# A two-layer graph network on one core: the last contraction in passes of 512 columns instead of 258

## The chip, the cores and the metric

The kernel runs on one core of a Trainium2 chip. The metric is the device time of one execution in microseconds. The engines are TensorE (PE, with its weight loads shown as PEld), VectorE (DVE), ScalarE (ACT), GpSimd (POOL) and SyncE (SP, which only issues transfers here).

## The reference

Two graph layers for 64 graphs of 128 nodes with 128 features. The second layer makes a vector for each pair of nodes, normalises it and sums over the neighbours with the weights of the adjacency matrix; nearly all the work is there.

```python
# layer 0
A_hat = A + eye(N);  d = (sum(A_hat, -1) + 1e-6) ** -0.5
x = layernorm(x + relu((d * A_hat * d) @ x @ W.T + b))
# layer 1, for every pair (i, j) of nodes
hi, hj = x @ W1[:128], x @ W1[128:]
h = relu(hi[:, :, None, :] + hj[:, None, :, :] + b1)   # b, i, j, 128
y = layernorm(h @ W2 + b2) * gamma + beta
out = einsum('bij,bijh->bih', adj, y)
x = layernorm(x + out)
```

## The kernel before

Everything is fp32. A graph is called a batch in the code; the loop runs over 64 of them. Within a batch the nodes j are grouped into 32 groups of four (UNITS), and two groups are a pair, so there are 16 pairs. A unit is the 128 x 128 slab of h for one node.

For each pair, VectorE (`half_units`, L426) and ScalarE (L632, L637, L645) make the eight slabs of h, two of each group of four on either engine. For the pairs in SUMMED, GpSimd first adds u and v for ScalarE's four slabs (`add_uv`, L336), and ScalarE then applies the relu to all four in one instruction (`summed_units`, L637); of such a pair ScalarE also takes over one of VectorE's slabs (`unit_of_vector`, L632). GATE says behind which pair of VectorE each sum of GpSimd starts. TensorE multiplies the slabs with the centred second weight (`products`, L773) into one of three places in PSUM (`ring`), in column strips of 32, four of them side by side. ScalarE copies the pair's result to SBUF (`move_a`, L654, into `a`), where two nodes' values alternate, and VectorE takes mean and variance with one instruction for two nodes (`take_stats`, L434, into `st`). The units run three pairs ahead of the products, the statistics one pair behind.

Twice a batch, with 16 groups each, the variances become weights: GpSimd (`raw_variance`, `variance`), ScalarE (L675, L680: logarithm and exponential) and GpSimd again (`newton`, `weights`, L302 to L318), whose product with the adjacency is written into `z`, a band in which a window of 32 columns holds the weights of two nodes at the right place and zeros beside them. TensorE then contracts `a` with those windows into `contr` (`contract_half`, L789). Half 0 of a batch stands behind pair 14, half 1 behind pair 7 of the next batch. A matmul of it takes two nodes: 2 x 129 columns, the 129th being a one, so that the sum of the weights comes out as well. Of each row of `contr` only one of the two blocks of 129 is wanted; VectorE reads both with masks behind pair 11 (`pick_even`, `pick_odd`, L464, L468), adds the bias by the sum of the weights (`sum_row`, L473), takes the mean away (`level`, L478) and scales (L482). GpSimd adds this to the residual (`combine`, L350), VectorE and GpSimd normalise, and SyncE stores.

Layer 0 of the next batch runs on the same engines in between: small matmuls into `misc`, a single bank of PSUM (L758: `support` behind pair 3, `linear` behind 5, `transpose_x1` behind 9, `project` behind 11), each of 4 matmuls. The trace shows each fp32 matmul as two halves. The order on each engine is the order of the code; semaphores tie the engines together.

Of the kernel before, what the change touches and what calls it, by code (L numbers as in the profile page):

```python
# [5 lines left out]
def gnn_two_layer_kernel(nc: bass.Bass, x, adj, adj_t, w0_t, b0, w1, b1, w2, b2, gamma, beta, ident_in, diag4_in, out):  # L6
    fp32 = mybir.dt.float32
    ALU = mybir.AluOpType
# [17 lines left out]

    SUMMED = (8, 9, 11, 13, 15, 3)

    GATE = (5, 6, 9, 11, 13, 1)
    SUMBUF = 3  # L30
    RING = 3
# [6 lines left out]
    ZW = 32  # L38
    ZP = ZW - 2
    EPS = 1e-5  # L40
# [9 lines left out]
    with ctx:  # L50
        def sb(name, shape):
            return ctx.enter_context(nc.sbuf_tensor(name, shape, fp32))
# [28 lines left out]
        b2c = sb("b2c", [N, HID])  # L81
        parity = sb("parity", [N, 2])
        acc = sb("acc", [N, 2, HID + 1])
        accb = sb("accb", [N, HID])
# [22 lines left out]

        a = sb("a", [N, 2 * GROUPS, 2 * (HID + 1)])
        st = sb("st", [N, N, 3])
# [5 lines left out]
        nw = sb("nw", [N, 4, HALFN])  # L115
        z = sb("z", [N, ZP + ZW * (N // 2)])
        accsum = sb("accsum", [N, 2])
# [27 lines left out]
        nw_w = sem("nw_w")  # L145
        w_ready = sem("w_ready")
        contracted = sem("contracted")

# [23 lines left out]
        u_late = sem("u_late")  # L172
        uv_late = sem("uv_late")

        picking = sem("picking")
# [82 lines left out]
        def _(gp):  # L258
# [4 lines left out]
            gp.memset(z[:, :], 0.0).then_inc(filled, 1)  # L263
            gp.memset(a[:, :, 2 * HID:2 * HID + 2], 1.0).then_inc(filled, 1)
            gp.wait_ge(filled, N_FILLED)
# [42 lines left out]
            def weights(s, half, at):  # L308
                k = half_no(s, half)
                C = HALF // COLG  # L310
                n0 = half * C * UNITS
                adj_v = adjt[:, ds(at, 1), :].rearrange("p o (q r) -> p (o q) r", q=COLG)[:, :, n0:n0 + C * UNITS]
                gp.tensor_tensor(nw[:, 3, :].rearrange("p (c q e) -> p q c e", q=COLG, e=UNITS), adj_v.rearrange("p q (c e) -> p q c e", e=UNITS),  # L313
                                 y0[:, :].rearrange("p (c q e) -> p q c e", q=COLG, e=UNITS), ALU.mult).then_inc(nw_w, 1)
                gp.wait_ge(nw_w, k)
                gp.wait_ge(nw_c, k)
                z_v = z[:, ZW * half * HALFN // 2:ZW * (half + 1) * HALFN // 2].rearrange("p (u r) -> p u r", r=ZW)[:, :, ZP:ZW]
                gp.tensor_tensor(z_v, nw[:, 3, :].rearrange("p (u r) -> p u r", r=2), nw[:, 2, :].rearrange("p (u r) -> p u r", r=2), ALU.mult).then_inc(w_ready, 1)  # L318

            def add_uv(s, n, first):  # L320
                p = SUMMED[n]
                before = SUMMED[n - SUMBUF]
                b = s + 1 if n == len(SUMMED) - 1 else s
                late = int(p >= EARLY)
                gp.wait_ge(u_late if late else u_early, b)
                gp.wait_ge(uv_late if late else uv_early, b)

                if n >= SUMBUF:
                    gp.wait_ge(h_act, (s - 1) * PAIRS + (before + 1))
                elif not first:  # L330
                    gp.wait_ge(h_act, ((s - 1) if n == SUMBUF - 1 else (s - 2)) * PAIRS + (before + 1))

# [32 lines left out]
            def iteration(s, first, last):  # L365
# [54 lines left out]
        def _(ve):  # L420
# [9 lines left out]
            def take_stats(p, part):  # L430

                g, b = 2 * p + part // 2, part % 2
                n0 = UNITS * g + 2 * b
                last = ve.bn_stats(st[:, n0:n0 + 2, :].rearrange("p e c -> p (e c)"), a[:, 2 * g + b, 0:2 * HID])  # L434
                if part == 3:
                    last.then_inc(a_stat, 1)
# [24 lines left out]

            def pick_even(s):
                ve.wait_ge(contracted, half_no(s, 1))
                ve.tensor_scalar(acc[:, 0, :], contr[:, 0:HID + 1], parity[:, 0:1], None, ALU.mult).then_inc(picking, 1)  # L464

            def pick_odd(s):
                ve.wait_ge(picking, s)
                ve.scalar_tensor_tensor(acc[:, 1, :], contr[:, HID + 1:2 * HID + 2], parity[:, 1:2], acc[:, 0, :], ALU.mult, ALU.add).then_inc(picked, 1)  # L468

            def sum_row(s):  # L470

                ve.wait_ge(picked, s)
                ve.scalar_tensor_tensor(accb[:, :], b2c[:, :], acc[:, 1, HID:HID + 1], acc[:, 1, 0:HID], ALU.mult, ALU.add,  # L473
                                        accum_out=accsum[:, 0:1]).then_inc(acc_sum, 1)
# [17 lines left out]
            def iteration(s, first, last):  # L492
# [3 lines left out]
                for p in range(PAIRS):  # L496
# [32 lines left out]
                    if p > 0 or not first:  # L529
                        ve.wait_ge(a_moved, base + p)  # L530
                    for part in range(4):
                        if p > 0 or not first:
                            take_stats(done, part)
                        if p == 11 and part == 0 and not first:
                            pick_even(s - 1)
                        if p == 11 and part == 1 and not first:
                            pick_odd(s - 1)
                        if p == 11 and part == 2 and not first:
                            sum_row(s - 1)
# [40 lines left out]
            iteration(1, True, False)  # L580
            ve.tensor_tensor(parity[:, :], diag4[:, 0:2], diag4[:, 2:4], ALU.add).then_inc(b2s, 1)
            ve.wait_ge(b2s, 6)
            with ve.Fori(2, BATCH) as s:
# [7 lines left out]
            end = BATCH % SLOTS  # L591
            ve.wait_ge(w_ready, k - 1)
            ve.wait_ge(a_stat, BATCH * PAIRS)
# [16 lines left out]
            ve.wait_ge(nw_c, k)  # L610
            z_v = z[:, ZW * HALFN // 2:ZW * HALFN].rearrange("p (u r) -> p u r", r=ZW)[:, :, ZP:ZW]
            ve.tensor_tensor(z_v, nw[:, 3, :].rearrange("p (u r) -> p u r", r=2), nw[:, 2, :].rearrange("p (u r) -> p u r", r=2), ALU.mult).then_inc(w_ready, 1)  # L612
            pick_even(BATCH)
            pick_odd(BATCH)
            sum_row(BATCH)
# [11 lines left out]
        def _(ac):  # L627
# [6 lines left out]
            def summed_units(s, p):  # L634
                n = SUMMED.index(p)
                ac.wait_ge(uplusv_ready, ((s - 1) * len(SUMMED) if p == SUMMED[-1] else (s - 1) * len(SUMMED) + (n + 1)))
                ac.activation(h[:, p % HRING, :, :].rearrange("p (g e) n -> p g e n", g=2)[:, :, VUNITS:UNITS, :], uplusv[:, n % SUMBUF, :, :, :],  # L637
                              ACT.Relu).then_inc(h_act, 1)
# [9 lines left out]
            def move_a(s, p, base):  # L648
                if p % HALFP == 0:
# [3 lines left out]
                r = 2 * TURN[p]  # L653
                ac.activation(a[:, 4 * p:4 * p + 4, :].rearrange("p c (w e) -> p c e w", e=2)[:, :, :, 0:HID],  # L654
                              ring[:, r:r + 2, :].rearrange("p r x -> p (r x)").rearrange("p (c e w) -> p c e w", c=4, e=2),
# [87 lines left out]
            move_v(1, uv_late)  # L743
            for p in range(1, LEAD):
                half_units(p)
            iteration(1, True, False)
# [7 lines left out]
        def _(pe):  # L754
# [22 lines left out]
            def contract_half(s, half):  # L777
# [66 lines left out]
            warm(18, TURN[PAIRS - 4])  # L844
            contract_half(BATCH, 1)


# [22 lines left out]
```

## Time and profile before

| | |
|---|---|
| median of 3 runs | 2412.54 us (2408.93 to 2418.21) |
| profiled execution | 2395.22 us |
| its span | 2393.4 us, granted TensorE clock 0.999 of full speed |
| TensorE busy | 2370.6 us (99%) |
| VectorE busy | 2304.7 us (96%) |
| ScalarE busy | 2247.7 us (94%) |
| GpSimd busy | 1143.7 us (48%) |

The span is from the first to the last instruction. Busy time is the time in which at least one instruction of an engine is open, so instructions that overlap are counted once, and what an instruction costs its engine is the distance of two starts, not its duration. Matmul ends are modelled.

### The profile page before, as it was taken

To read this page: it belongs to the slowest core of one execution; us is meant where nothing else is said; L and a number is where in the kernel's file an instruction comes from. 1 tells how busy PE (TensorE), PEld (TensorE's weight loads), DVE (VectorE), ACT (ScalarE), POOL (GpSimd) and SP (SyncE) were. 2 spreads that over 40 slices of the span, in tenths; PEclk is the share of its full clock that TensorE was granted. 3 is DMA by queue.
4 is the path that set the end of the run, shared out by engine and by line. 5 is a ranking of instruction groups with operands and counts; after the bars stand their busy time and mean duration, and the time that the engine had idled before them with its cause. 6 is when DMAs were issued, how large, how long until landed. Compare 5 with 4: busy or idle time off the path is not lost.

```text
span 2393.4 us, 178149 instructions
## 1 busy us (share of the span) xinstructions
PE 2370.6 (99%) x76346; PEld 2227.6 (93%) x76346; DVE 2304.7 (96%) x8728; ACT 2247.7 (94%) x4996; POOL 1143.7 (48%) x2303
## 2 busy tenths in 40 slices
PE   8999999999999999999999999999999999999998
PEld 7998999999999999999999999999999999999997
DVE  7999999999999999999999999999999999999997
ACT  7999999999999999999999999999999999999996
POOL 3454544544544444445454454444554444445443
PEclk9999999999999999999999999999999999999999
DMA  1000000000000000000000000000000000000000
GB/s 27 9 13 8 13 13 8 13 13 9 13 8 13 13 8 13 12 9 13 8 13 13 8 13 11 10 13 8 13 13 8 13 12 10 13 8 13 13 5 7
DMA packets 39057, 27.30 MB, mean 11 GB/s; under 512 B 4528, under 2 KB 38448, under 8 KB 38448
## 3 DMA queue, kind: packets, MB, share of 16 engines
q1 hardware_dynamic: 37584, 17.06, 2.6%
q8 instruction: 601, 9.85, 1.7%
q10 hardware_dynamic: 864, 0.33, 0.1%
q14 instruction: 8, 0.07, 0.0%
HBM read 13.18 MB, written 4.19 MB: 7 GB/s over the span
## 4 chain that ended last, share of the span: by engine, by line
PE 95%; ACT 3%; DVE 1%; issue 1%; DMA 0%; ACTq 0%; POOL 0%; POOLq 0%; DVEq 0%
PE ring L773 72%; PE contr L789 20%; PE misc L758 3%; ACT h L645 1%; ACT a L654 1%; DVE st L434 0%; DVE h L426 0%; DMA b1c<-in_b 0%; ACT h L637 0%; ACT h L632 0%; ACTq L730 0%; ACT uv L659 0%; ACT uv L662 0%; ACT lnv L675 0%; ACT x1t L670 0%
## 5 line engine op out<-in xcount | busy, mean ns | idle before, releaser
L773 PE MATMUL ring<-w2m,h 128*32 128x128 f32 x65536 | 1895.3, 273 | 4.2 <-issue 2.3
L773 PEld LDWEIGHTS ring<-w2m,h 128*32 128x32 f32 x65536 | 1839.3, 110 | 29.2 <-issue 11.7
L434 DVE BATCH_NORM_STATS2 st<-a 128x6 f32<-128x256 f32 x4096 | 1446.8, 410 | 67.7 <-ACT a L654 65.6
L654 ACT ACTIVATE a<-ring 128x1024 f32<-128x1024 f32 x1024 | 1219.2, 1191 | 118.2 <-PE ring L773 117.9
L426 DVE TENSOR_SCALAR h<-uv 128x128 f32<-128x128 f32 x3712 | 864.5, 286 | 1.4 <-ACT uv L662 1.4
L645 ACT ACTIVATE h<-uv 128x128 f32<-128x128 f32 x2564 | 824.7, 418 | 0.1
L336 POOL TENSOR_TENSOR uplusv<-uv 128x512 f32<-128x512 f32 x383 | 399.6, 1043 | 437.2 <-DVE h L426 437.2
L789 PE MATMUL contr<-a,z 128*32 128x258 f32 x8192 | 513.2, 395 | 1.1 <-DVE z L612 1.1
L789 PEld LDWEIGHTS contr<-a,z 128*32 128x32 f32 x8192 | 347.0, 109 | 115.1 <-POOL z L318 4.0
L302 POOL TENSOR_TENSOR nw<-y,var 128x64 f32<-128x64 f32 x127 | 46.1, 363 | 429.1 <-ACT y L680 429.1
L637 ACT ACTIVATE h<-uplusv 128x512 f32<-128x512 f32 x383 | 247.1, 645 | 0.0
L632 ACT ACTIVATE h<-uv 128x128 f32<-128x128 f32 x384 | 158.2, 412 | 0.0
L291 POOL TENSOR_SCALAR sq<-st,b2len,sums 128x64 f32<-128x64 f32 x127 | 90.9, 716 | 49.4 <-DVE st L434 48.3
L297 POOL TENSOR_SCALAR var<-var_raw 128x64 f32<-128x64 f32 x127 | 55.5, 437 | 20.3 <-POOL var_raw L293 20.2
L280 POOL TENSOR_SCALAR l0rs<-l0mv 128x1 f32<-128x1 f32 x64 | 14.7, 230 | 105.3 <-DVE l0mv L456 105.3
L354 POOL TENSOR_SCALAR eprs<-epmv 128x1 f32<-128x1 f32 x64 | 18.9, 295 | 77.9 <-DVE epmv L490 77.9
L293 POOL TENSOR_TENSOR var_raw<-sq,st 128x64 f32<-128x64 f32 x127 | 43.3, 341 | 19.2 <-POOL sq L291 9.6
L659 ACT ACTIVATE uv<-misc,b1c 128x128 f32<-128x128 f32 x128 | 49.2, 385 | 1.2 <-PE misc L758 1.2
L318 POOL TENSOR_TENSOR z<-nw 128x64 f32<-128x64 f32 x127 | 44.7, 352 | 10.0
L304 POOL TENSOR_TENSOR nw<-nw,y 128x64 f32<-128x64 f32 x127 | 40.9, 322 | 9.9
L313 POOL TENSOR_TENSOR nw<-adjt,y 128x64 f32<-128x64 f32 x127 | 40.9, 322 | 0.1
L306 POOL TENSOR_SCALAR nw<-nw 128x64 f32<-128x64 f32 x127 | 30.9, 243 | 20.3 <-POOL nw L304 20.3
(79 smaller groups left out, 1000.7 us busy)
## 6 DMA issues: line engine op xcount, KB each, us to landing
adjn<-in_adj SPq DMA_DIRECT2D x64, 64.0 KB, 2.0
nodes<-in_x SPq DMA_DIRECT2D x64, 64.0 KB, 2.1
adjt<-in_adj_t SPq DMA_DIRECT2D x64, 64.0 KB, 2.6
out<-adjn SPq DMA_DIRECT2D x64, 64.0 KB, 1.6
ident<-in_ident ACTq DMA_DIRECT2D x1, 64.0 KB, 2.3
w0t<-in_w_t ACTq DMA_DIRECT2D x1, 64.0 KB, 2.2
b0r<-in_b ACTq DMA_DIRECT2D x1, 64.0 KB, 3.2
w2raw<-in_w SPq DMA_DIRECT2D x1, 64.0 KB, 3.1
```

What stands on the lines that cost most here:

```text
L291: gp.tensor_scalar(sq[:, :], st[:, n0:n0 + HALFN, 1], b2len[:, 2:3], sums[:, 3:4], ALU.mult, ALU.add).then_inc(sq_ready, 1)
L297: gp.tensor_scalar(var[:, :], var_raw[:, :], 1.0 / HID, EPS, ALU.mult, ALU.max).then_inc(var_ready, 1)
L336: gp.tensor_tensor(uplusv[:, n % SUMBUF, :, :, :], u.unsqueeze(3).broadcast_to([HID, 2, UNITS - VUNITS, N]), uv[:, late, 1, :].unsqueeze(1 ...
L426: last = ve.tensor_scalar(h[:, p % HRING, half * UNITS + e, :], uv[:, late, 1, :], uv[:, late, 0, i:i + 1], 0.0, ALU.add, ALU.max)
L434: last = ve.bn_stats(st[:, n0:n0 + 2, :].rearrange("p e c -> p (e c)"), a[:, 2 * g + b, 0:2 * HID])
L632: ac.activation(h[:, p % HRING, UNITS + e, :], uv[:, late, 1, :], ACT.Relu, bias=uv[:, late, 0, i:i + 1])
L637: ac.activation(h[:, p % HRING, :, :].rearrange("p (g e) n -> p g e n", g=2)[:, :, VUNITS:UNITS, :], uplusv[:, n % SUMBUF, :, :, :], ACT.R ...
L645: last = ac.activation(h[:, p % HRING, half * UNITS + e, :], uv[:, late, 1, :], ACT.Relu, bias=uv[:, late, 0, i:i + 1])
L654: ac.activation(a[:, 4 * p:4 * p + 4, :].rearrange("p c (w e) -> p c e w", e=2)[:, :, :, 0:HID], ring[:, r:r + 2, :].rearrange("p r x -> p ...
L758: last = pe.matmul(to[c:c + 32, :], stationary[:, c:c + 32], moving, start=start, stop=stop)
L773: last = pe.matmul(ring[c:c + 32, 2 * TURN[p] + half, HID * e:HID * (e + 1)], h[:, p % HRING, half * UNITS + e, c:c + 32], w2m[:, :], star ...
L789: last = pe.matmul(contr[32 * q:32 * q + 32, 0:2 * HID + 2].rearrange("p (e w) -> p e w", e=2), z[:, at:at + ZW], a[:, 2 * g + b, :].rearr ...
```

## The change

A contraction matmul now takes a whole group of four nodes, 512 columns that are contiguous in `a`, so that a visit has 16 matmuls and not 32. The ones go out of `a`. `contr` now holds four blocks of 128 a row, of which one is wanted; VectorE reads all four with the masks in `diag4` (`pick_first`, then `pick` three times), with a step of two values, since two nodes alternate. The sum of the weights comes by another way: GpSimd writes the weights a second time, ordered by node (`weights_by_node`, into `wn`), four matmuls of two columns add them up into `misc` (`sum_weights`, behind the contraction of half 1), and VectorE copies the sum to SBUF (`keep_wsum`, at its pair 9), before TensorE's next use of `misc`. Beside that, pairs 14 and 2 join SUMMED, so that GpSimd makes eight sums a batch, with four buffers instead of three.

```diff
-    SUMMED = (8, 9, 11, 13, 15, 3)
-    GATE = (5, 6, 9, 11, 13, 1)
-    SUMBUF = 3
+    SUMMED = (8, 9, 11, 13, 14, 15, 2, 3)
+    HERE = 6
+    GATE = (5, 6, 9, 11, 13, 14, 0, 1)
+    SUMBUF = 4
-        a = sb("a", [N, 2 * GROUPS, 2 * (HID + 1)])
+        a = sb("a", [N, GROUPS, UNITS * HID])
...
+            def weights_by_node(s, half):
+                C = HALF // COLG
+                if half == 0:
+                    after_earlier(gp, wsum_made, s - 1)
+                gp.tensor_tensor(wn[:, :, half * C:(half + 1) * C, :], nw[:, 3, :].rearrange("p (c q e) -> p q c e", q=COLG, e=UNITS),
+                                 nw[:, 2, :].rearrange("p (c q e) -> p q c e", q=COLG, e=UNITS), ALU.mult).then_inc(wn_ready, 1)
...
                     weights(s - 1, 1, back)
+                    weights_by_node(s - 1, 1)
...
+                add_uv(s, 5, first)
                 newton(s, 0)
                 weights(s, 0, here)
+                weights_by_node(s, 0)
+                if not last:
+                    add_uv(s, 6, first)
                 if not first:
                     combine(s - 1)
                 if not last:
-                    add_uv(s, 5, first)
+                    add_uv(s, 7, first)
...
-            def pick_even(s):
+            def keep_wsum(s):
+                ve.wait_ge(wsum_made, s)
+                ve.tensor_scalar(wsum[:, :], misc[:, 1, 0:1], 1.0, None, ALU.mult).then_inc(wsum_kept, 1)
+            def pick_first(s):
                 ve.wait_ge(contracted, half_no(s, 1))
-                ve.tensor_scalar(acc[:, 0, :], contr[:, 0:HID + 1], parity[:, 0:1], None, ALU.mult).then_inc(picking, 1)
+                ve.tensor_scalar(acc[:, 0, :], contr[:, 0:2 * HID].rearrange("p (w r) -> p r w", r=2)[:, 0, :], diag4[:, 0:1], None, ALU.mult).then_inc(picking, 1)
-            def pick_odd(s):
+            def pick(s, e):
+                block = contr[:, 2 * HID * (e // 2):2 * HID * (e // 2 + 1)].rearrange("p (w r) -> p r w", r=2)[:, e % 2, :]
+                ve.wait_ge(picking, 3 * (s - 1) + e)
+                last = ve.scalar_tensor_tensor(acc[:, e % 2, :], block, diag4[:, e:e + 1], acc[:, 1 - e % 2, :], ALU.mult, ALU.add)
+                last.then_inc(picked if e == UNITS - 1 else picking, 1)
...
                         ve.wait_ge(a_moved, base + p)
+                    if p == 9 and not first:
+                        keep_wsum(s - 1)
...
-                    for b in range(2):
-                        for q in range(COLG):
-                            g = COLG * step + q
-                            at = ZP + ZW * (2 * g + b) - (UNITS * step + 2 * b)
-                            last = pe.matmul(contr[32 * q:32 * q + 32, 0:2 * HID + 2].rearrange("p (e w) -> p e w", e=2), z[:, at:at + ZW],
-                                             a[:, 2 * g + b, :].rearrange("p (w e) -> p e w", e=2),
-                                             start=(step == 0 and b == 0), stop=(step == 2 * HSTEPS - 1 and b == 1))
+                    for q in range(COLG):
+                        g = COLG * step + q
+                        at = ZP + ZW * g - UNITS * step
+                        last = pe.matmul(contr[32 * q:32 * q + 32, :], z[:, at:at + ZW], a[:, g, :],
+                                         start=(step == 0), stop=(step == 2 * HSTEPS - 1))
+            def sum_weights(s):
+                pe.wait_ge(wn_ready, half_no(s, 1))
+                pe.wait_ge(lin_scaled, min(s + 2, BATCH))
+                for q in range(COLG):
+                    last = pe.matmul(misc[32 * q:32 * q + 32, 1, 0:2], wn[:, q, :, :].rearrange("p c e -> p (c e)"), ones[:, :], start=True, stop=True)
+                last.then_inc(wsum_made, 1)
             def transpose_x1(s):
+                after_earlier(pe, wsum_kept, s - 2)
                 pe.wait_ge(x1_ready, s)
...
                         contract_half(s - 1, 1)
+                        sum_weights(s - 1)
```

The order on TensorE from the contraction of half 1 behind pair 7 to the transposes of the next batch's layer 0 behind pair 9, before:

```order
L789 MATMUL contr<-a,z 32x258 [waits a_moved,w_ready]
L789 MATMUL contr<-a,z 32x258 x31
L773 MATMUL ring<-w2m,h 32x128 [waits a_moved,h_act,h_dve]
L773 MATMUL ring<-w2m,h 32x128 x31
L773 MATMUL ring<-w2m,h 32x128 [waits a_moved,h_act,h_dve]
L773 MATMUL ring<-w2m,h 32x128 x31
L758 MATMUL misc<-ident,x1s 32x128 [waits x1_ready]
L758 MATMUL misc<-ident,x1s 32x128 x3
```

The same place on TensorE in the changed kernel (L823 is `contract_half`, L832 `sum_weights`, L808 `products`, L793 the small matmuls):

```order
L823 MATMUL contr<-a,z 32x512 [waits a_moved,w_ready]
L823 MATMUL contr<-a,z 32x512 x15
L832 MATMUL misc<-ones,wn 32x2 [waits lin_scaled,wn_ready]
L832 MATMUL misc<-ones,wn 32x2 x3
L808 MATMUL ring<-w2m,h 32x128 [waits a_moved,h_act,h_dve]
L808 MATMUL ring<-w2m,h 32x128 x31
L808 MATMUL ring<-w2m,h 32x128 [waits a_moved,h_act,h_dve]
L808 MATMUL ring<-w2m,h 32x128 x31
L793 MATMUL misc<-ident,x1s 32x128 [waits x1_ready,wsum_kept]
L793 MATMUL misc<-ident,x1s 32x128 x3
```

The contraction has half as many matmuls, the four of the sum follow it, and the transposes have a second semaphore, which VectorE raises.

The order on VectorE at its pairs 8 and 9 (units of a later pair, then the statistics of the pair before), before:

```order
L460 TENSOR_SCALAR x1s<-l,l0mv,l0rs 128x128 [waits l0_rstd]
L426 TENSOR_SCALAR h<-uv 128x128
L434 BN_STATS st<-a 128x6 [waits a_moved]
L434 BN_STATS st<-a 128x6 x3
L426 TENSOR_SCALAR h<-uv 128x128 x4
```

What follows there is the wait for ScalarE's copy of pair 8 on the first of four statistics. In the changed kernel (L446 is `half_units`, L454 `take_stats`, L484 `keep_wsum`):

```order
L480 TENSOR_SCALAR x1s<-l,l0mv,l0rs 128x128 [waits l0_rstd]
L446 TENSOR_SCALAR h<-uv 128x128
L454 BN_STATS st<-a 128x6 [waits a_moved]
L454 BN_STATS st<-a 128x6 x3
L446 TENSOR_SCALAR h<-uv 128x128 x4
L484 TENSOR_SCALAR wsum<-misc 128x1 [waits wsum_made,a_moved]
L454 BN_STATS st<-a 128x6 x4
```

The copy of the sum stands ahead of those statistics, and the wait for ScalarE's copy (a_moved) now stands on it.

## Rows read from the trace of the kernel before

**Rows 1.** The page: busy time by engine, and the chain that ended last.
```profile
PE 2370.6 (99%) x76346; PEld 2227.6 (93%) x76346; DVE 2304.7 (96%) x8728; ACT 2247.7 (94%) x4996; POOL 1143.7 (48%) x2303
PE 95%; ACT 3%; DVE 1%; issue 1%; DMA 0%; ACTq 0%; POOL 0%; POOLq 0%; DVEq 0%
```

**Rows 2.** The chain in order of time, 912 to 940 us: start, length, what.
```profile
919.84 3.49 PE ring L773 x128
923.34 0.22 PE misc L758 x8
...
932.73 3.75 PE contr L789 x63
```

**Rows 3.** Waits: who for whom, total us, times, longest.
```profile
DVE st L434 <- ACT a L654: 65.6, 198, 2.6
```

**Rows 4.** Groups by line and shape: busy us, mean ns, idle before.
```profile
L645 ACT ACTIVATE h<-uv 128x128 f32<-128x128 f32 x2564 | 824.7, 418 | 0.1
...
L336 POOL TENSOR_TENSOR uplusv<-uv 128x512 f32<-128x512 f32 x383 | 399.6, 1043 | 437.2 <-DVE h L426 437.2
...
L637 ACT ACTIVATE h<-uplusv 128x512 f32<-128x512 f32 x383 | 247.1, 645 | 0.0
...
L318 POOL TENSOR_TENSOR z<-nw 128x64 f32<-128x64 f32 x127 | 44.7, 352 | 10.0
...
L444 DVE SCALAR_TENSOR_TENSOR l<-misc,deg,b0r 128x128 f32<-128x128 f32 x64 | 21.4, 335 | 5.0 <-PE misc L758 5.0
...
L448 DVE SCALAR_TENSOR_TENSOR l<-l,nodes 128x128 f32<-128x128 f32 x64 | 17.3, 270 | 0.0
...
L478 DVE TENSOR_SCALAR accsum<-accsum 128x1 f32<-128x1 f32 x64 | 8.7, 136 | 0.0
```

**Rows 5.** Timelines of VectorE and weight loads, 993 to 998 us.
```profile
996.76 1.41 DVE L434 BATCH_NORM_STATS2 st<-a 128x6 f32<-128x256 f32 x4 [0.16 <-ACT a L654]
996.73 0.31 PEld L758 LDWEIGHTS misc<-ident,x1s 128*32 128x32 f32 x8
```

**Rows 6.** Timelines of VectorE and weight loads, 1177 to 1184 us.
```profile
1180.00 0.86 DVE L426 TENSOR_SCALAR h<-uv 128x128 f32<-128x128 f32 x4
1180.86 1.41 DVE L434 BATCH_NORM_STATS2 st<-a 128x6 f32<-128x256 f32 x4
1181.00 0.30 PEld L758 LDWEIGHTS misc<-ident,x1s 128*32 128x32 f32 x8
```

**Rows 7.** Timelines of VectorE and weight loads at the program's end.
```profile
2383.06 0.23 DVE L612 TENSOR_TENSOR z<-nw 128x64 f32<-128x64 f32 x1
2383.34 0.37 PEld L789 LDWEIGHTS contr<-a,z 128*32 128x32 f32 x9 [1.26 <-DVE z L612]
2387.72 0.35 DVE L468 SCALAR_TENSOR_TENSOR acc<-contr,parity,acc 128x129 f32<-128x129 f32 x1
2388.10 0.35 DVE L473 SCALAR_TENSOR_TENSOR accb<-b2c,acc 128x128 f32<-128x128 f32 x1
2388.50 0.15 DVE L478 TENSOR_SCALAR accsum<-accsum 128x1 f32<-128x1 f32 x1
```

**Rows 8.** Timeline of VectorE at its pair 11, 1001 to 1004 us.
```profile
1001.53 0.34 DVE L464 TENSOR_SCALAR acc<-contr,parity 128x129 f32<-128x129 f32 x1
1001.78 0.42 DVE L434 BATCH_NORM_STATS2 st<-a 128x6 f32<-128x256 f32 x1
...
1002.71 0.34 DVE L473 SCALAR_TENSOR_TENSOR accb<-b2c,acc 128x128 f32<-128x128 f32 x1
...
1002.97 0.42 DVE L434 BATCH_NORM_STATS2 st<-a 128x6 f32<-128x256 f32 x1
```

**Rows 9.** VectorE's units: ns min/median/max; timelines of GpSimd and VectorE near 1005.
```profile
L426 DVE TENSOR_SCALAR h<-uv x3712: 243/276/531, 16.1 to 2370.7; 128x128 f32<-128x128 f32 x196
1005.72 0.46 POOL L350 TENSOR_TENSOR ep<-ep 128x128 f32<-128x128 f32 x1
1005.60 1.06 DVE L426 TENSOR_SCALAR h<-uv 128x128 f32<-128x128 f32 x4
```

More of the change, by code:

```diff
@@ L38, in gnn_two_layer_kernel @@
     ZW = 32
-    ZP = ZW - 2
+    ZP = ZW - UNITS
     EPS = 1e-5
@@ L81, in gnn_two_layer_kernel @@
         b2c = sb("b2c", [N, HID])
-        parity = sb("parity", [N, 2])
-        acc = sb("acc", [N, 2, HID + 1])
+        ones = sb("ones", [N, 2])
+        wsum = sb("wsum", [N, 1])
+        acc = sb("acc", [N, 2, HID])
         accb = sb("accb", [N, HID])
@@ L115, in gnn_two_layer_kernel @@
         nw = sb("nw", [N, 4, HALFN])
-        z = sb("z", [N, ZP + ZW * (N // 2)])
+        z = sb("z", [N, ZP + ZW * GROUPS])
+        wn = sb("wn", [N, COLG, GROUPS // COLG, UNITS])
         accsum = sb("accsum", [N, 2])
@@ L146, in gnn_two_layer_kernel @@
         w_ready = sem("w_ready")
+        wn_ready = sem("wn_ready")
         contracted = sem("contracted")
@@ L173, in gnn_two_layer_kernel @@
         uv_late = sem("uv_late")
+        wsum_made = sem("wsum_made")
+        wsum_kept = sem("wsum_kept")
         picking = sem("picking")
@@ L316, in weights @@
                 gp.wait_ge(nw_c, k)
-                z_v = z[:, ZW * half * HALFN // 2:ZW * (half + 1) * HALFN // 2].rearrange("p (u r) -> p u r", r=ZW)[:, :, ZP:ZW]
-                gp.tensor_tensor(z_v, nw[:, 3, :].rearrange("p (u r) -> p u r", r=2), nw[:, 2, :].rearrange("p (u r) -> p u r", r=2), ALU.mult).then_inc(w_ready, 1)
+                z_v = z[:, ZW * half * HALF:ZW * (half + 1) * HALF].rearrange("p (u r) -> p u r", r=ZW)[:, :, ZP:ZW]
+                gp.tensor_tensor(z_v, nw[:, 3, :].rearrange("p (u r) -> p u r", r=UNITS), nw[:, 2, :].rearrange("p (u r) -> p u r", r=UNITS), ALU.mult).then_inc(w_ready, 1)
+            def weights_by_node(s, half):
[4 more added lines that the diff above has]
+                                 nw[:, 2, :].rearrange("p (c q e) -> p q c e", q=COLG, e=UNITS), ALU.mult).then_inc(wn_ready, 1)
             def add_uv(s, n, first):
@@ L330, in add_uv @@
                 elif not first:
-                    gp.wait_ge(h_act, ((s - 1) if n == SUMBUF - 1 else (s - 2)) * PAIRS + (before + 1))
+                    gp.wait_ge(h_act, (s - 2 if n + SUMBUF < HERE else s - 1) * PAIRS + (before + 1))
                 gp.wait_ge(h_dve, (b - 1) * PAIRS + (GATE[n] + 1))
@@ L433, in take_stats @@
                 n0 = UNITS * g + 2 * b
-                last = ve.bn_stats(st[:, n0:n0 + 2, :].rearrange("p e c -> p (e c)"), a[:, 2 * g + b, 0:2 * HID])
+                last = ve.bn_stats(st[:, n0:n0 + 2, :].rearrange("p e c -> p (e c)"), a[:, g, 2 * b * HID:2 * (b + 1) * HID])
                 if part == 3:
@@ L460, in make_x1 @@
                 ve.tensor_scalar(x1s[:, :], l0[:, 1, :], l0mv[:, 0:1], l0rs[:, 1:2], ALU.subtract, ALU.mult).then_inc(x1_ready, 1)
-            def pick_even(s):
+            def keep_wsum(s):
+                ve.wait_ge(wsum_made, s)
+                ve.tensor_scalar(wsum[:, :], misc[:, 1, 0:1], 1.0, None, ALU.mult).then_inc(wsum_kept, 1)
+            def pick_first(s):
                 ve.wait_ge(contracted, half_no(s, 1))
-                ve.tensor_scalar(acc[:, 0, :], contr[:, 0:HID + 1], parity[:, 0:1], None, ALU.mult).then_inc(picking, 1)
-            def pick_odd(s):
-                ve.wait_ge(picking, s)
-                ve.scalar_tensor_tensor(acc[:, 1, :], contr[:, HID + 1:2 * HID + 2], parity[:, 1:2], acc[:, 0, :], ALU.mult, ALU.add).then_inc(picked, 1)
+                ve.tensor_scalar(acc[:, 0, :], contr[:, 0:2 * HID].rearrange("p (w r) -> p r w", r=2)[:, 0, :], diag4[:, 0:1], None, ALU.mult).then_inc(picking, 1)
[4 more added lines that the diff above has]
+                last.then_inc(picked if e == UNITS - 1 else picking, 1)
             def sum_row(s):
                 ve.wait_ge(picked, s)
-                ve.scalar_tensor_tensor(accb[:, :], b2c[:, :], acc[:, 1, HID:HID + 1], acc[:, 1, 0:HID], ALU.mult, ALU.add,
+                ve.wait_ge(wsum_kept, s)
+                ve.scalar_tensor_tensor(accb[:, :], b2c[:, :], wsum[:, :], acc[:, 1, :], ALU.mult, ALU.add,
                                         accum_out=accsum[:, 0:1]).then_inc(acc_sum, 1)
@@ L534, in iteration @@
                         if p == 11 and part == 0 and not first:
[L535 to L538, printed above, removed]
+                            pick_first(s - 1)
+                        if p == 11 and part > 0 and not first:
+                            pick(s - 1, part)
+                        if p == 11 and part == 3 and not first:
                             sum_row(s - 1)
@@ L610, in _ @@
             ve.wait_ge(nw_c, k)
[L611 to L614, printed above, removed]
+            z_v = z[:, ZW * HALF:2 * ZW * HALF].rearrange("p (u r) -> p u r", r=ZW)[:, :, ZP:ZW]
+            ve.tensor_tensor(z_v, nw[:, 3, :].rearrange("p (u r) -> p u r", r=UNITS), nw[:, 2, :].rearrange("p (u r) -> p u r", r=UNITS), ALU.mult).then_inc(w_ready, 1)
+            ve.tensor_tensor(wn[:, :, C:2 * C, :], nw[:, 3, :].rearrange("p (c q e) -> p q c e", q=COLG, e=UNITS),
+                             nw[:, 2, :].rearrange("p (c q e) -> p q c e", q=COLG, e=UNITS), ALU.mult).then_inc(wn_ready, 1)
+            keep_wsum(BATCH)
+            pick_first(BATCH)
+            for e in range(1, UNITS):
+                pick(BATCH, e)
             sum_row(BATCH)
@@ L744, in _ @@
             for p in range(1, LEAD):
+                if p in SUMMED:
+                    unit_of_vector(p)
                 half_units(p)
```

13 lines of the change are left out of this document (6 added, 7 removed).

## The prediction

> **What bounds the kernel now.** I read the page first, then the chain that ended last in order of time, then the waits, and then timelines at the places that the change touches. The page shows TensorE busy for 99% of the span and the last chain on it for 95%, with VectorE and ScalarE close behind [rows 1]. The chain in order of time shows why: product visits and contraction visits follow one another on TensorE without a hole [rows 2]. A batch can be added up from these rows: 16 pairs of products at 3.49/2 = 1.745 us, two contraction visits at 3.75, five small matmul groups at 0.22 make 36.5 us, and 64 of them are 2336 of the 2393 us. So what the change does to TensorE's own time, and to what TensorE waits for, sets the result; ScalarE and GpSimd matter only where they make it wait. In the waits the longest on a busy engine is VectorE's for ScalarE's copies, 65.6 us, 1.02 us a batch [rows 3]. That 1.02 us is what VectorE can take on before it becomes the bound.
>
> **Part 1: the contraction.** Each visit had 32 matmuls over 258 columns, which the trace records as 64 halves, and gets 16 over 512, 32 halves. In columns that is 64 x 258 = 16512 against 32 x 512 = 16384, nearly the same, so the only gain is in what a column costs. Products cost 3.49 us for 128 halves of 128 columns, 27.3 ns a half and 0.213 ns a column; a contraction visit of 3.75 us costs 58.6 ns a half and 0.227 ns a column [rows 2]. Two things differ between them: products read w2m in one run, the contraction reads its row of a with a step of two values, in two runs of 129. After the change it reads 512 values in one run, as products do. At the products' price a visit takes 16384 x 0.213 = 3.49 us, 0.26 less. At the price of a contraction column as it is now it takes 3.72 us; on a straight line through the two halves (27.3 ns at 128 columns, 58.6 at 258: 0.241 a further column) a half of 512 takes 119.8 ns and a visit 3.83 us, 0.08 more than now. I take 3.49, since the read becomes like the products': 128 visits x 0.26 = **-33.3 us**, with +10 as the other end.
>
> The Trainium skill ("TensorE: Matmul & The Clock Gate", Back-to-back issue gap) gives a matmul in a stream a fixed cost of about 2.5 ns beside its columns. Four halves run side by side, so a half of 128 columns lasts 4 x 27.3 = 109.1 ns here; by that rule 106.6 of them are columns, and 512 columns take 428.9 ns, a visit 8 x 0.429 = 3.43 us, an estimate. The sum would then be 8 us lower, at about 2401. The trace agrees at 128 columns, but not at 258, where the rule gives 217 ns and the rows 234.
>
> **Part 2: the sum of the weights.** Four matmuls of two columns, eight halves, a batch on TensorE. Its semaphores have long come: the weights by node follow z by one short GpSimd instruction, of z's own kind at 0.35 us [rows 4], while the contraction runs 3.5. The nearest row for its cost is a small group of eight halves of 128 columns, 0.22 us [rows 2]. The columns shrink to two, but each half still loads 32 columns of weights, and eight such loads take 0.31 us from the first start to the last end, the first of them under the matmuls before [rows 5]. If half of the 0.22 hides under the last contraction half, it costs 0.11; if none of the 0.31 hides, that. I take 0.22: 64 x 0.22 = **+14.1 us**, ends 7 and 20.
>
> **Part 3: a new wait of TensorE.** The transposes behind pair 9 now also wait until VectorE has copied the sum out of misc. That copy stands at VectorE's pair 9, and takes over the wait for ScalarE's copy of pair 8. So it starts where the first statistics start now: at 996.76 us in one batch, after a wait for just that copy, and TensorE's first transpose weights were loaded at 996.73 [rows 5]. In another batch it is 1180.86 and 1181.00 [rows 6]. The copy of one column from PSUM: the same form from SBUF takes 136 ns, and a 128-column operation from PSUM takes 335 where one from SBUF takes 270 [rows 4], so about 200 ns; from VectorE's end to TensorE's next load it takes 0.05 (z ends at 2383.29, the load starts at 2383.34 [rows 7]). The loads can then start 0.25 us behind the statistics' present start: 0.28 late in the first batch, 0.11 in the second, 0.20 in the mean. Nothing on TensorE goes past a waiting matmul, so pairs 10 on are late as well, and the next link of the chain with them: 62 x 0.20 = **+12.4 us**. Ends: nothing, if the copy takes under 0.1, and 0.30 a batch (19 us).
>
> **Part 4: VectorE.** Two reads of contr become four. One takes 0.25 us of the engine (1001.53 to 1001.78), so +0.50. The last read, the row sum and the mean now follow each other without statistics between them. Where they stand so at the program's end, a read goes on to the sum after 0.38 us and the sum to the mean after 0.40 [rows 7], against 0.25 and 0.26 to the next statistics in the loop [rows 8]: +0.27. The copy of the sum: +0.10. Two units fewer: 2 x 0.195 (1180.00 to 1180.86, four in 0.86 with a tail of 0.08 [rows 6]) = -0.39. GpSimd's two new small products may each lie over units: a unit lasts 276 ns in the median and up to 531, and four beside the addition of ep took 1.06 instead of 0.86 [rows 9]; +0.15. In all +0.63 a batch, under the 1.02 of idle time, and TensorE's batch shrinks by less than 0.1. So VectorE stays covered; for batches where it comes late to pair 9, I add 0.03 x 62 = **+1.9 us**. Without that cover each tenth of a microsecond costs up to 6 us. The reads now also step by two values in PSUM, which no row shows. The price lies between nothing and that of 128 further values, 0.13 us a read (four statistics over 256 values take 1.41 us, the last 0.42 of it, so 0.33 each; a unit over 128 takes 0.195 [rows 6, 8]): up to 0.53 a batch. I take nothing, as at one value at a time the step need not count, and keep 0.53 for a rival.
>
> **Part 5: GpSimd and ScalarE.** Two more sums of 1.04 us start behind the units of pairs 13 and 14 or 0 and so lie beside the statistics (four take 1.41 [rows 6]); GpSimd is idle half the time [rows 1, 4]. ScalarE loses, by its mean durations, 2 x (4 x 0.418 - 0.418 - 0.645) = 1.2 us a batch [rows 4]; it has 3% of the chain [rows 1], so what that could give is small, and I count nothing.
>
> **End of the program.** One more small product, a copy and two more chained reads of 0.38 us, less a shorter visit: **+1.1 us**.
>
> **Sum.** -33.3 + 14.1 + 12.4 + 1.9 + 1.1 = -3.8 us against the profiled execution's 2395.2: 2391.4. That execution was 0.7% below the median of the runs, 2412.5; taking the same change there gives **2409 us**.
>
> **The rivals.**
> The wait doesn't bite: the copy is short, or TensorE's pair 9 ends later relative to ScalarE's copy than now. Then -33.3 + 14.1 + 1.1 = -18, 2394. For it: in the second batch only 0.11 us is missing [rows 6]. Against: in the first, the transposes' loads come ahead of the place of the copy [rows 5].
> Slower, a contraction column that costs what it does now: at 3.72 us a visit the whole is -3.8 + 14.1 + 12.4 + 3 = +26, 2438. It decides from 3.52 us a visit on (29.5 us of other costs over 128 visits), above which the gain no longer pays for the sum and the wait. For it speaks that each of the four column strips reads a row of its own, where products share one; against it that the read becomes contiguous. The Trainium skill ("SBUF — State Buffer", the box on cachelines under Door 1) says that two hits in a 16-byte line are enough for full bandwidth; a step of two fp32 values has just two, so by the page the step is not what makes the contraction dear, and this rival would be the case. The rows show 0.227 against 0.213 for some reason, and the step is the plainest one.
> Slower, reads of PSUM with a step: 0.53 us more on VectorE uses up the 1.02 (0.63 + 0.53), VectorE comes to pair 9 late, and the transposes wait some 0.3 longer: +18, 2427. The same box gives PSUM lines of 8 bytes, so that each value read would be a line of its own; it says so for matmuls, and no run here shows it for VectorE.
>
> **How the numbers follow.** My forecast 0.42, its own range 2400 to 2418; no wait 0.28; the dear column 0.16; the dear read 0.14. A change of 0.5%, 12 us, is about what a measurement of this kernel tells from none. Faster by more: 0.28 and a small part of the forecast, 0.31. Slower by more: 0.16 and 0.14 less what ends within, 0.27. The same: 0.42. The range goes from the no-wait case with a little gain, 2391, to the dear column, 2436.
>
> **What would show it.** In the profile after: contraction visits of 3.4 to 3.5 us in the chain (3.7 refutes part 1); the group of the sums at 0.2 us; TensorE's transposes waiting for the copy of the sum, some 60 times, 0.1 to 0.3 us each (if they don't, part 3 is wrong and the kernel is faster); reads of contr at about 335 ns (450 is the dear read); VectorE still waiting for ScalarE's copies. I am wrong most likely in part 3, where the two ends of a wait are 0.2 us apart.

## The result and the profile after

The changed kernel takes 2385.4 us (median of 4 runs, 2381.6 to 2386.4) against 2411.5 for the kernel before on the same chip: a ratio of 0.9885, 95% interval 0.9861 to 0.9908, 26 us faster. Forecast were 2409 us, 4 us faster, in a range from 2391 to 2436. So the gain was missed, and the time lies below the range.

The profiled executions show only part of it: the span goes from 2393.4 to 2384.6 us, 8.8 us. The profiled execution of before was 16 us under the median of its own timed runs; that of after was within 1 us of its median. In two later executions, one of each kernel, the spans are 2400.1 and 2367.3 us, 32.8 apart, and a second timed ratio is 0.9886, nearly the same as the first. What differs between executions of one kernel is in the last section. The experiments below therefore go by timed ratios, and stages are read from the traces.

The page of the changed kernel, busy time and chain by engine, for [rows 1]:

```profile
span 2384.6 us, 171924 instructions
PE 2352.1 (99%) x72762; PEld 2077.6 (87%) x72762; DVE 2326.0 (98%) x8792; ACT 2198.0 (92%) x4743; POOL 1321.9 (55%) x2557
PE 93%; DVE 4%; ACT 1%; issue 1%; DMA 0%; ACTq 0%; POOL 0%; POOLq 0%; DVEq 0%
```

TensorE is still the bound, and its busy time fell by 18.5 us, while VectorE's rose by 21.3 to 98% and it is now on 4% of the chain. The chain of the changed kernel in order of time (start, length, what), for [rows 2]:

```profile
928.99 3.43 PE contr L823 x32
932.42 8.73 PE ring L808 x320
941.16 0.22 PE misc L793 x8
941.38 3.49 PE ring L808 x128
944.87 0.22 PE misc L793 x8
945.09 3.49 PE ring L808 x128
948.58 3.50 PE contr L823 x30
952.08 0.05 PE misc L832 x7
952.13 3.52 PE ring L808 x128
955.67 0.43 PE misc L793 x8
```

A contraction visit is one half's matmuls in a row. That of half 0 lasts 3.43 us here; half 1 and the small matmuls of the sum, which run partly among its last ones, take 3.50 + 0.05. Products are as they were, 3.49 for two pairs. The transposes at 955.67 hold the chain for 0.43 instead of 0.22, and the reason is in the timelines of VectorE and of the weight loads at that place, for [rows 5, 6]:

```profile
954.70 0.84 DVE L446 TENSOR_SCALAR h<-uv 128x128 f32<-128x128 f32 x4
955.47 0.14 DVE L484 TENSOR_SCALAR wsum<-misc 128x1 f32<-128x1 f32 x1
955.54 1.38 DVE L454 BATCH_NORM_STATS2 st<-a 128x6 f32<-128x256 f32 x4
955.66 0.16 PEld L793 LDWEIGHTS misc<-ident,x1s 128*32 128x32 f32 x8 [0.28 <-DVE wsum L484]
```

The copy of the sum (L484) starts behind the four units, ends at 955.61, and the transposes' weights are loaded 0.05 us later; the loads had been idle for 0.28 us. The waits of the changed kernel (who for whom, total us, times, longest), for [rows 3]:

```profile
PEld ring L808 <- issue: 54.0, 165, 1.0
DVE st L454 <- ACT a L687: 16.7, 44, 3.1
DVE wsum L484 <- ACT a L687: 11.3, 23, 0.9
PEld misc L793 <- DVE wsum L484: 8.1, 29, 0.5
PE misc L793 <- DVE wsum L484: 0.4, 2, 0.2
```

VectorE's wait for ScalarE's copies shrank from 65.6 to 16.7 + 11.3 us, so more than half of its cover is used. Its groups of the new operations (busy us, mean ns, idle before), for [rows 4, 8]:

```profile
L488 DVE TENSOR_SCALAR acc<-contr,diag 128x128 f32<-128x128 f32 x64 | 21.4, 334 | 0.0
L494 DVE SCALAR_TENSOR_TENSOR acc<-contr,diag,acc 128x128 f32<-128x128 f32 x192 | 64.2, 334 | 0.1
L484 DVE TENSOR_SCALAR wsum<-misc 128x1 f32<-128x1 f32 x64 | 9.7, 152 | 15.4 <-ACT a L687 11.3 <-PE misc L832 3.7
```

### The profile page after: what moved, and what is told of

It reads as the page before. It is cut to its first block, busy times and chain, and to the rows that moved or that the text cites. A ratio compares the mean times of both kernels' runs of the same rounds, so it can differ in the third digit from the quotient of the medians.

```text
span 2384.6 us, 171924 instructions
## 1 busy us (share of the span) xinstructions
PE 2352.1 (99%) x72762; PEld 2077.6 (87%) x72762; DVE 2326.0 (98%) x8792; ACT 2198.0 (92%) x4743; POOL 1321.9 (55%) x2557
## 4 chain that ended last, share of the span: by engine, by line
PE 93%; DVE 4%; ACT 1%; issue 1%; DMA 0%; ACTq 0%; POOL 0%; POOLq 0%; DVEq 0%
PE ring L808 72%; PE contr L823 18%; PE misc L793 3%; DVE st L454 2%; DVE h L446 1%; ACT h L678 1%; ACT a L687 1%; PE misc L832 0%; DMA b1c<-in_b 0%; DVE acc L494 0%; ACTq L763 0%; DVE x1s L480 0%; DVE l L464 0%; ACT h L664 0%; DVE l0st L472 0%
## 5 line engine op out<-in xcount | busy, mean ns | idle before, releaser
L808 PE MATMUL ring<-w2m,h 128*32 128x128 f32 x65536 | 1906.7, 273 | 12.6 <-issue 8.4
L808 PEld LDWEIGHTS ring<-w2m,h 128*32 128x32 f32 x65536 | 1828.2, 110 | 66.2 <-issue 54.0
L454 DVE BATCH_NORM_STATS2 st<-a 128x6 f32<-128x256 f32 x4096 | 1444.5, 409 | 23.1 <-ACT a L687 16.7
L446 DVE TENSOR_SCALAR h<-uv 128x128 f32<-128x128 f32 x3584 | 845.6, 288 | 0.7 <-ACT uv L695 0.7
L351 POOL TENSOR_TENSOR uplusv<-uv 128x512 f32<-128x512 f32 x510 | 532.6, 1044 | 440.4 <-DVE h L446 438.1
L678 ACT ACTIVATE h<-uv 128x128 f32<-128x128 f32 x2056 | 659.3, 413 | 0.1
L823 PE MATMUL contr<-a,z 128*32 128x512 f32 x4096 | 476.2, 593 | 1.2 <-DVE z L640 1.0
L823 PEld LDWEIGHTS contr<-a,z 128*32 128x32 f32 x4096 | 191.8, 110 | 182.0 <-issue 137.3
L670 ACT ACTIVATE h<-uplusv 128x512 f32<-128x512 f32 x510 | 330.1, 647 | 0.0
L664 ACT ACTIVATE h<-uv 128x128 f32<-128x128 f32 x512 | 212.3, 415 | 0.0
L494 DVE SCALAR_TENSOR_TENSOR acc<-contr,diag,acc 128x128 f32<-128x128 f32 x192 | 64.2, 334 | 0.1
L832 PEld LDWEIGHTS misc<-ones,wn 128*32 128x32 f32 x512 | 25.4, 110 | 28.8 <-issue 22.5
```

Source lines behind the costliest of these rows:

```text
L351: gp.tensor_tensor(uplusv[:, n % SUMBUF, :, :, :], u.unsqueeze(3).broadcast_to([HID, 2, UNITS - VUNITS, N]), uv[:, late, 1, :].unsqueeze(1 ...
L446: last = ve.tensor_scalar(h[:, p % HRING, half * UNITS + e, :], uv[:, late, 1, :], uv[:, late, 0, i:i + 1], 0.0, ALU.add, ALU.max)
L494: last = ve.scalar_tensor_tensor(acc[:, e % 2, :], block, diag4[:, e:e + 1], acc[:, 1 - e % 2, :], ALU.mult, ALU.add)
L664: ac.activation(h[:, p % HRING, UNITS + e, :], uv[:, late, 1, :], ACT.Relu, bias=uv[:, late, 0, i:i + 1])
L678: last = ac.activation(h[:, p % HRING, half * UNITS + e, :], uv[:, late, 1, :], ACT.Relu, bias=uv[:, late, 0, i:i + 1])
L808: last = pe.matmul(ring[c:c + 32, 2 * TURN[p] + half, HID * e:HID * (e + 1)], h[:, p % HRING, half * UNITS + e, c:c + 32], w2m[:, :], star ...
```

## The experiments

The kernels ran in groups of four, four and three, each group beside runs of its own of the kernel before, against which its ratios are. They are told here by subject, not in the order in which they ran. The theory was at first the forecast's: a cheaper contraction, paid back by the sum and by the wait for its copy. The rivals were a price of the step in the reads, on either engine, and the eight sums.

**The kernel before, unchanged.** No edit.

> The kernel before once more, unchanged. Its profiled execution took 2395.2 us and its timed runs 2409 to 2418, while the changed kernel's profile and timed runs agree within 5 us. If the first profile was a lucky execution (theory 1: TensorE's own work explains the gain, and the profile that I summed against lay low), a new profile has a span near 2410 us and shows 0.25 us more a batch of stalls on TensorE, between pairs 4 and 8 above all. If executions of this kernel scatter by themselves (theory 2), the five rounds spread over 10 us or more and the new profile may lie anywhere between 2393 and 2416. Ratio to the kernel before 1.00 by both.

Measured: 2401.9 us, ratio 1.0004 (0.9995 to 1.0013), with a profiled execution at its median. Its span of 2400.1 us is not near the 2410 of the first theory, and the timed runs spread over 6.6 us where the second asked for 10 or more. The level of such a group differs from the first by some 0.5%, for both kernels alike (the change, once more, is 2370.3 below), so that only ratios are compared across groups.

**The copy of the sum one step earlier.** VectorE's copy is issued at the start of pair 9, ahead of its four units and of the wait for ScalarE's copy:

```diff
                 for p in range(PAIRS):
...
+                    if p == 9 and not first:
+                        keep_wsum(s - 1)
...
                         ve.wait_ge(a_moved, base + p)
-                    if p == 9 and not first:
-                        keep_wsum(s - 1)
```

> The changed kernel with the copy of the sum at the start of VectorE's pair 9, ahead of the units, so that it no longer takes over the wait for ScalarE's copy of pair 8. Theory 1 (TensorE waits there 0.13 to 0.16 us a batch): the first transpose follows pair 9's last matmul after 0.01 us instead of 0.14, and the kernel is 8 to 10 us faster than the changed one, about 2376. Rival (VectorE is the bound by now, and the wait only shows it): the stall moves to another place, to the products that wait for units, and the time stays within 3 us of 2385.

> The kernel with the early copy once more, beside the two others on the same chip. If the copy's place is worth what the first comparison gave, the ratio to the kernel before is again 0.984 to 0.987 and the transposes' first matmul follows the last matmul of pair 9 within 0.05 us. If that result came from another level of that chip, the ratio is that of the change, 0.988 to 0.990.

Measured: 2365.3 us, 0.9855 (0.984 to 0.987), and the second time 2361.9 us, 0.9824 (0.9807 to 0.984). In the waits no transposes wait for `wsum` any more, and from the last matmul of pair 9 to the first of the transposes it is 0.03 us in the mean in both, where the changed kernel has 0.14 and 0.19. VectorE and the weight loads in the second of the two runs:

```profile
947.76 0.13 DVE L484 TENSOR_SCALAR wsum<-misc 128x1 f32<-128x1 f32 x1
947.81 0.86 DVE L446 TENSOR_SCALAR h<-uv 128x128 f32<-128x128 f32 x4
948.61 1.40 DVE L454 BATCH_NORM_STATS2 st<-a 128x6 f32<-128x256 f32 x4
948.60 0.11 PEld L793 LDWEIGHTS misc<-ident,x1s 128*32 128x32 f32 x1
```

The copy is done 0.7 us before the loads want to start. Against the change's 0.9885 and 0.9886, from other groups, the wait was worth 0.3 to 0.6%, 7 to 15 us; 62 times the difference in the mean gap, 0.11 to 0.16, is 7 to 10. This version has the lowest ratios measured here.

**The copy later.** The opposite edit: behind two of the four statistics.

```diff
-                    if p == 9 and not first:
-                        keep_wsum(s - 1)
                     for part in range(4):
                         if p > 0 or not first:
                             take_stats(done, part)
+                        if p == 9 and part == 1 and not first:
+                            keep_wsum(s - 1)
```

> The change with VectorE's copy of the sum two statistics later, 0.67 us by their duration of 335 ns. If TensorE's transposes wait for that copy with nothing to spare, which is the theory, their wait grows from 0.14 to 0.19 us by 0.67 us to about 0.83 us, and 62 batches lose some 40 us: a ratio of 1.00 to 1.01. If pair 9 has slack behind it, or the wait measured in the change belongs to something else, the ratio stays at 0.988 to 0.991.

Measured: 2409.9 us, 1.0029 (1.0019 to 1.0039), beside the early copy's 0.9824. Its waits:

```profile
PEld misc L793 <- DVE wsum L484: 50.4, 62, 1.0
PE misc L793 <- DVE wsum L484: 33.7, 62, 0.7
```

Every one of 62 batches waits, 0.81 us in the load's row; the mean gap ahead of the transposes is 0.82 us, 0.63 to 0.68 more than in the two executions of the change, close to the 0.67 by which the copy was put off. The ratio is 0.0143 above the change's, 34 us, for 62 x 0.63 = 39 to 62 x 0.68 = 42. So this wait has little slack behind it: most of what is added to the copy's start is added to the time.

**The change with the six sums of before.** GATE, the buffers and GpSimd's order go back with them; the other edits are kept.

```diff
-    SUMMED = (8, 9, 11, 13, 14, 15, 2, 3)
...
+    SUMMED = (8, 9, 11, 13, 15, 3)
...
```

> The changed contraction with six sums by GpSimd as before (pairs 14 and 2 back to four units of ScalarE and two units more of VectorE). Theory 1 (the gain is the contraction): within 6 us of the changed kernel, 2385 to 2391, a little slower since VectorE gets 0.39 us a batch back. Rival (the eight sums bring the gain, by ScalarE being ahead): 2400 or more.

Measured: 2379.8 us, 0.991 (0.9894 to 0.9925). Its rows for the wait:

```profile
PEld misc L790 <- DVE wsum L481: 15.7, 42, 0.7
PE misc L790 <- DVE wsum L481: 5.3, 19, 0.4
```

The mean gap ahead of the transposes grows to 0.26 us: with two units more a batch (3712 against 3584) VectorE comes to the copy later.

**The eight sums alone**, in the kernel before:

```diff
-    SUMMED = (8, 9, 11, 13, 15, 3)
...
+    SUMMED = (8, 9, 11, 13, 14, 15, 2, 3)
...
```

> The kernel before with eight sums by GpSimd and nothing else of the change. Theory 1: within 6 us of the kernel before. Rival (the eight sums bring the gain): 2390 to 2400.

Measured: 2398.6 us, 0.9993 (0.9984 to 1.0002). By themselves they are worth nothing that shows; VectorE's wait for ScalarE's copies merely grows, to 82.5 us.

**The change once more, for its level, and early copy with six sums.** The first has no edit, the second is both edits from above.

> The changed kernel once more, beside fresh runs of the kernel before on one chip. The kernel before took 2409 to 2418 us in the first comparison and 2397 to 2409 in the second. If the first comparison was inflated by that, the ratio is now 0.991 to 0.994 (15 to 22 us faster) at 2380 to 2386 us; if the chip shifts both kernels alike, the ratio stays at 0.9885.

> The changed contraction with the early copy of the sum and six sums by GpSimd. Against the early copy with eight sums, VectorE has 0.39 us a batch more to do. If TensorE is the bound there, within 4 us of 2365; if VectorE is, 10 to 25 us slower, 2375 to 2390, as with the late copy, where six sums were at 2380.

Measured: the change 2370.3 us, 0.9886 (0.9869 to 0.9903); the early copy with six sums 2370.9 us, 0.9884 (0.9867 to 0.990). With the copy early the mean gap ahead of the transposes is still 0.15 us there, where it is 0.03 with eight sums: VectorE, idle for 26 us in all, comes later to its work. So the two further sums, worth nothing that shows in the kernel before, are worth some 6 us in the change (0.991 to 0.9886, intervals that just overlap) and 7 to 14 under the early copy (0.9884 to 0.9855 or 0.9824), all of this across groups. That relief of VectorE counts from where its cover is used up is the reading that fits; the gaps, 0.26 against 0.14 to 0.19 and 0.15 against 0.03, go the same way.

**Only the step taken out of the contraction.** The kernel before, with its 32 matmuls of 258 columns, whose reads of `a` become contiguous; the masks' reads of `contr` take the step instead.

```diff
-                            last = pe.matmul(contr[32 * q:32 * q + 32, 0:2 * HID + 2].rearrange("p (e w) -> p e w", e=2), z[:, at:at + ZW],
-                                             a[:, 2 * g + b, :].rearrange("p (w e) -> p e w", e=2),
+                            last = pe.matmul(contr[32 * q:32 * q + 32, 0:2 * HID + 2], z[:, at:at + ZW],
+                                             a[:, 2 * g + b, :],
...
```

> The kernel before with nothing changed but the order in which the contraction reads a: 258 values in one run instead of two runs of 129 with a step of two, so that the result alternates in contr and VectorE's two reads get the step. If the step makes a column dear (my theory), a visit falls from 3.73 to 3.48 us (16 times 217 ns) and the kernel gains up to 128 x 0.25 = 32 us: about 2370, faster than the changed kernel, since neither the sum nor the new wait is there. If the number of passes makes it dear (rival: a fixed cost for each half), a visit stays at 3.73 and the time at that of the kernel before. The reads of contr stay at 335 ns by both.

Measured: 2368.0 us, 0.987 (0.9853 to 0.9886): as good as the whole change, from this alone. A visit in its chain:

```profile
944.25 3.55 PE ring L773 x128
947.80 3.49 PE contr L789 x64
951.29 0.73 PE ring L773 x25
```

3.49 us where [rows 2] have 3.75; the distance of two halves in a visit is 218.9 ns per strip instead of 234.2. In the mean a visit, up to the next product, is 0.24 us shorter; 0.24 x 128 = 31 us, and the measured ratio comes to 31 us too.

**Only the step put back into the change.** The matmuls keep 512 columns, but read `a` with a step of two; the masks read contiguously.

```diff
-                        last = pe.matmul(contr[32 * q:32 * q + 32, :], z[:, at:at + ZW], a[:, g, :],
+                        last = pe.matmul(contr[32 * q:32 * q + 32, :].rearrange("p (c e w) -> p c e w", c=2, e=2), z[:, at:at + ZW], a[:, g, :].rearrange("p (c w e) -> p c e w", c=2, e=2),
...
```

> The changed kernel, reading the 512 values with a step of two (four runs of 128), so that contr holds four blocks in one piece and VectorE's reads have no step. If the step makes a column dear, a visit is 3.7 us instead of 3.43 and the kernel 128 x 0.27 = 34 us slower than the changed one, about 2418. If the number of passes does, a visit stays at 3.43 us and the time at 2385.

Measured: 2392.8 us, 0.9975 (0.9962 to 0.9988). A visit in its chain:

```profile
934.99 3.61 PE contr L823 x31
938.61 8.74 PE ring L808 x288
```

A half of 512 columns takes 454.5 ns per strip instead of 430.4 (the visit 3.62 in the mean), so 0.19 us a visit, 24 us in all, is the price of the step, and 0.9975 - 0.9886 = 0.0089 is 21 us. The two experiments together settle that the order in which `a` is read made the contraction dear. Both change the step and the number of runs at once (two of 129 values, four of 128, against one), so what each has by itself is not shown; "the step" stands for both here.

**The sum of the weights three times.** The four small matmuls are issued three times over in the early-copy kernel, and the last group's result is kept.

```diff
-                for q in range(COLG):
+                for q in [r for _ in range(3) for r in range(COLG)]:
```

> The early copy, with the small matmuls of the sum of weights issued three times instead of once in each batch (each group starts afresh, so the output stays the same). By the prediction's price of 0.22 us for one group, two more cost 0.44 us a batch, 28 us in 64 batches, a ratio near 0.997. By the visits of the changed kernel, where a group seems to cost 0.07 us, two more cost 0.14 us a batch, 9 us, a ratio near 0.989.

Measured: 2372.6 us, 0.9873 (0.9856 to 0.989), beside 0.9824 without the repeats. Its chain at the place:

```profile
942.72 3.48 PE contr L823 x30
946.20 0.18 PE misc L832 x23
946.38 3.56 PE ring L808 x128
```

From the visit's start to the next product it is 3.66 us in the mean, with one group 3.51: 0.075 us for each further group. The times say 10.7 us for 128 groups, 0.084 each, though the two ratios leave room for about half or one and a half times that.

## Why the prediction was wrong

The frame of the forecast held: TensorE sets the time, the contraction's gain is paid back in part by the sum and a new wait, VectorE stays covered. But the sum was a small difference of large terms, and all of its errors fell on one side. By step:

- **Part 1, the contraction: right in mechanism, 5 us too small.** "I take 3.49, since the read becomes like the products'" is exactly what a contiguous read with 258 columns does. The change also halves the number of matmuls, and a visit takes 3.44 in the mean (half 0): 0.30 us less than the 3.74 of before, 128 x 0.30 = -38.4 where -33.3 was put. The halves' distances in contiguous reads are nearly on a line: 109.1 ns at 128 columns, 218.9 at 258, 430.4 at 512. The other two visits that the forecast weighed, 3.72 and 3.83 us (the dear column), are refuted by the chain itself, and the two experiments on the step show why.
- The Trainium skill ("TensorE: Matmul & The Clock Gate", Back-to-back issue gap) adds 2.5 ns a matmul to its columns; the prediction's estimates from it were 217 ns at 258 columns and 428.9 at 512. The traces agree within 2 ns for contiguous reads, 218.9 and 430.4. The 234.2 ns at 258 columns in the kernel before go with the step. The Trainium skill ("SBUF — State Buffer", the box on cachelines under Door 1) holds two hits in a 16-byte line to be enough for full bandwidth. The measurements decide otherwise here: a moving operand read with a step of two fp32 values costs 7% more at 258 columns (234.2 against 218.9 ns) and 6% at 512 (454.5 against 430.4).
- **Part 2, the sum of the weights: the term that was off most.** "If half of the 0.22 hides under the last contraction half, it costs 0.11 ... I take 0.22". It costs 0.075 to 0.084 us, 5 us instead of 14.1, below even the lower end of 7. Eight halves of two columns are not near eight halves of 128, whose 0.22 us in [rows 2] is 8 x 27.3 ns of columns. I had let the weight loads take the columns' place; they lie beside the matmuls, as the busy shares of 99% and 93% in [rows 1] already show.
- **Part 3, the wait: shown, and about right.** 0.20 us a batch was forecast; the mean gap ahead of the transposes grew from 0.01 to 0.14 in one execution and 0.19 in the other, 8 to 11 us for 12.4. The copy takes 0.15 instead of 0.20 us. The wait doesn't come in every batch: the lists of waits, which leave out what is under 0.15 us, have 29 and 37 weight loads that wait for it, where some 60 waits were forecast. The early copy takes the wait away and the later one adds to it what it is late. The rival "the wait doesn't bite" gave a time near the measured one, 2394, but for a reason that did not occur.
- **Part 4, VectorE: covered, as forecast, but with little left.** Reads with a step in PSUM take 334 ns in the change, and 334 without the step, over the same 128 values, where the step is put back into the contraction: no price, and the dear read is refuted. The idle time of VectorE in the whole program fell from 82 us to 52 and, in the second pair of runs, from 87 to 38. Its busy time rose by 21 and 17 us, some 0.3 us a batch and not 0.63; the rest of the idle time went because the batch became shorter. How late it comes to the copy is what its cover now decides.
- **Part 5, "I count nothing" for the two further sums: wrong in the changed kernel by some 6 us.** That is the comparison with six sums, whose intervals just overlap. The step missed that relief of VectorE is relief of the new wait: with six sums the gap is 0.26 us, with eight 0.14 to 0.19. What it is worth is thus inside the size of part 3 and isn't counted again below. Measured alone, the sums do nothing that shows.

With the measured sizes the sum is -38.4 + 5 + 8 to 11, and the program's end as forecast (+1.1, not measured by itself): -21 to -24 us. The two timed ratios give -27, the second with an interval from -23 to -31, and the two pairs of traces, less the stalls of the last section, -31. So 3 to 10 us are unaccounted for. Part of them lies in the products: from the start of a pair with a contraction visit behind it to the next pair, less those stalls, it is 0.33 us less in the first traces and 0.30 in the second, where the visit with the sum is 0.26 shorter. Times 128 that is 5 to 8 us; what these products no longer wait for is not shown.

What the forecast could not have read from its one trace is its base. The visits and gaps are the same in both traces of before, but the trace that it summed was 0.7% faster than its timed runs. A difference of 4 us had then to be judged against a scatter of 16.

## What to carry to other kernels

Look at the read pattern of a matmul's moving operand before its shape: here taking the step out of an SBUF read alone was worth as much as the whole change, without a wider pass, a sum apart or a new wait. When one engine's result frees a buffer for another that is the bound, issue the small instruction that frees it as soon as its input is there, ahead of any wait that belongs to the next work. And price a tiny matmul by its columns and its place in a stream, not by the nearest bigger group; where the forecast is a difference of terms many times its size, the range has to hold all terms erring on one side.

## What was not expected of the hardware

TensorE's stalls that no semaphore explains vary from execution to execution. "PEld ring <- issue", idle time of the weight loads alone, is 54.0 us in the first trace of the change and 42.0 in the second, 11.7 and 19.9 in two of the kernel before. The second trace of the change:

```profile
PEld ring L808 <- issue: 42.0, 137, 1.0
PE ring L808 <- issue: 3.6, 11, 0.7
```

They are not spread at random. Take as a hole a distance of over 0.15 us between the starts of two product matmuls, where 27 ns are usual, and leave out the first 25 us. Of 92 holes in the first trace of the change, 86 lie at the same two neighbouring places in a block of 256 TensorE instructions (matmuls, weight loads and semaphore waits, counted in the order of the trace); of 48 in the second, 42; in the two of the kernel before, 27 of 39 and 48 of 64. The places are the same in all four.

The holes at these places come to 31.2 and 14.6 us in the change, to 9.0 and 15.9 in the kernel before. Taken off the spans they leave 2353.4 and 2352.7 us, and 2384.4 and 2384.2: the executions of either kernel then agree within 1 us, and the two kernels are 31 us apart in both pairs (for the two traces of the early copy this leaves 4 us between them). So the holes are what made the first two profiles look only 8.8 us apart. They point to how TensorE's instructions, some 147,000 with the waits, reach it; but no run changed that, and the cause stays open.
